# The first layer norm of an attention and FP4-FFN kernel: subtraction on GpSimd, filler matmuls, and a new order of the first scores

## The chip, the cores and the metric

One Trainium2 chip, eight cores. Each core runs the same program on one of the eight sequences of the batch, and no core waits for another. The metric is the device time of one launch in microseconds, that of the slowest core; less is better.

## The reference

For each sequence x of 2048 tokens by 1024 features, in float32:

```python
xn = _layernorm(x)                         # mean and variance over the 1024 features
q, k, v = xn @ Wq + bq, xn @ Wk + bk, xn @ Wv + bv     # 16 query heads, 4 key/value heads, 64 wide
attn = softmax(causal(q / 8 @ k.T))
s = layernorm(attn @ v) * ln_g + ln_b
s = s @ Wo + bo
gate, up = fp4_linear(xn, w_gate), fp4_linear(xn, w_up)   # FP4 with a scale for each 16 values
g = silu(fp4_linear(silu(gate) * up, w_down))             # inner width 2816
out = x + s * g
```

## The kernel before

**Tiling.** Features lie on the partitions: a chunk of 512 tokens is a tile of 128 partitions by 8 by 512 (`XB`). There are four chunks. A projection (`project`, L739) is a group of eight matmuls of 128x128 weights with 512 tokens, accumulated in one bank of PSUM; V's are 256 columns wide. float32 matmuls appear in the trace as two instructions each.

**Order of the work.** The order is written out by hand. Ahead of the main loop stands a start: the norm of chunk 0, then the fourteen projections of `FIRST` (two K, two Q, four V, six Q). The main loop (`BLOCKS`) goes through the attention of 32 pairs of heads and chunks, with the other projections, the quantization of the FFN's weights and the next norms filled in by a planner; the FFN's matmuls follow.

**The first norm.** ScalarE squares the chunk's four pieces (`square(0, i)`), VectorE adds pairs (`first_sums`, L1276), and TensorE sums over the partitions with eight matmuls on a tile of ones (`first_stats`, L694): sums in `X_p[:, 0]`, sums of squares in `X_p[:, 1]`. VectorE's `first_moments` (L1285) makes `mu` (L1287) and the variance (L1289, L1291). `ln_rstd` (L1299) makes the reciprocal root in a chain of one big transpose (L1302), three tiny scalar operations (L1304 to L1308), nine tiny operations with tensors on both inputs (L1311 to L1315, three times) and a transpose out (L1317). `first_apply` (L1329) then subtracts `mu` (L1334) and multiplies by `rstd` (L1336), for each quarter of the chunk in turn; each multiplication raises `nm_v`. The first projection waits for `nm_v` ahead of each pair of its matmuls. SyncE stores the normed chunk (`xn_d[0]`) once `nm_v` is 4. GpSimd has nothing between a small memset and the casts of K and Q that wait for the first evictions.

**The projections.** A group of `FIRST` is evicted by ScalarE (`evict`, L947), which also issues the load of the weight tile two groups ahead (`next_w`, L942). With the groups n = 4 to 13 go pieces of the quantization: `absolutes` and `squares` on ScalarE (`follow`, L1052), `pieces` on VectorE (L1238). A weight unit is loaded, quantized and stored in place, in three buffers, so the load of unit 3 waits for the store of unit 0.

**The first scores.** A row's maximum must be known before its exponential, so `score` (L717) computes logits once in bf16 into `X_p`, ScalarE copies them (`score_copy`, L976, L982) and VectorE takes maxima (`row_max`, L1348). `X_p` is one buffer: each user waits until the last one was copied (`x_free`, L687). In the order of its users the statistics of chunk 1 (`ln_stats(1)`, copied by `stats_copy(1)`, L990, L994) stand ahead of the eight scores of the first two head pairs, and behind these the transpose of the maxima (`max_rows(0)`, L733). The scores follow the groups n = 8 to 13 of `FIRST`:

```python
            project(g, pj_bank(g), {})
            if n >= 8:
                for _ in range(spread(8, 6, n - 8)):
                    score(*early.pop(0))
```

`spread(8, 6, i)` (L61) gives 1, 1, 2, 1, 1, 2: two scores stand one behind the other at n = 10 and at n = 13. The first logits of the main loop wait for `max_cols(0)` (L1371, L1373), behind the last `row_max` of them and the copy of the transposed maxima (`max_copy`, L984, L988).

Of the kernel before, what the change touches and what calls it, by code (L numbers as in the profile page):

```python
# [52 lines left out]
def spread(total, n, i):  # L53

    return (i + 1) * total // n - i * total // n
# [242 lines left out]
def build_nc():  # L298
# [41 lines left out]
    def sem(nm):  # L340
        return cx.enter_context(nc.semaphore(nm))
# [113 lines left out]
    rm_v = sem("rm_v")  # L455
    cs_v = sem("cs_v")
    mu_v = sem("mu_v")
    mn_v = sem("mn_v")
    lb_v = sem("lb_v")
    ln_v = sem("ln_v")  # L460
# [24 lines left out]
    def pj_bank(g):  # L485

        n = PJ_NO[g]
        b = n % 4 if n < len(FIRST) else 3
        return ps[:, b * 512:b * 512 + 512]
# [128 lines left out]
    def pool_prog(gp):  # L618
        def cast_k(c):
            for r in range(2):  # L620
                gp.wait_ge(pj_a, PJ_NO["K", c, r] + 1)
                gp.tensor_copy(kb_t[:, r, c * 512:(c + 1) * 512], k_t[:, r, c * 512:(c + 1) * 512]).then_inc(kb_g, 1)

        def cast_q(pair):
            c, p = divmod(pair, NP)
            gp.wait_ge(pj_a, PJ_NO["Q", c, p] + 1)
            if pair >= 2:
                gp.wait_ge(x_pe, X_SC[pair - 2])
            gp.tensor_copy(qb_t[pair % 2], QA[c % 2][:, p, :]).then_inc(qb_g, 1)

        def load_x(c):
            last = PJ_NO["Q", c - 2, 7]
            gp.wait_ge(pj_pe, max(last, PJ_NO["V", c - 2, 3]) + 1)
            gp.wait_ge(xn_out[c % 2], 16)
            for i in range(4):
                gp.dma_start(out=XB[c % 2][:, 2 * i:2 * i + 2, :],
                             in_=xT[:, 2 * i:2 * i + 2, c * 512:(c + 1) * 512]).then_inc(x_in[c][i], 16)

        gp.memset(zero, 0.0).then_inc(cs_v, 1)
        def add_bias(g):  # L640
            _, c, t = g
            gp.wait_ge(pj_a, PJ_NO[g] + 1)
            gp.tensor_tensor(v_t[:, 4 * c + t, :], v_t[:, 4 * c + t, :], bv_t, ALU.add).then_inc(vv_g, 1)

        cast_k(0)
        cast_q(0)
        cast_q(1)
        gp.wait_ge(c_in, 9 * 16)
        for t in range(4):
            add_bias(("V", 0, t))  # L650
        for blk, (pair, b) in enumerate(BLOCKS):
            if b == 0 and pair % NP == 6 and pair + 2 < PAIRS:
                cast_k((pair + 2) // NP)
            if b == 0 and pair + 2 < PAIRS:
                cast_q(pair + 2)
            if b < 2:
                for e in range(2):
                    g = 2 * blk + e
                    off = 128 * (2 * b + e)
                    gp.wait_ge(e_a, g + 1)  # L660
                    pr = probs[g % 4][:, :, off:off + 128]
                    gp.affine_select(pr, pr, pattern=[[0, 2], [1, 128]], compare_op=ALU.is_ge, fill=0.0,
                                     base=0, channel_multiplier=-1).then_inc(mk_g, 1)
            if blk - 1 in FILL and FILL[blk - 1][0] == "V":
                add_bias(FILL[blk - 1])

            if blk in (1, 17):
                load_x(2 + blk // 17)

        def load_unit(k):  # L670
            if k - 3 >= NPRE:
                gp.wait_ge(ud_out[k % 3], 16 * own(k - 3))
            else:
                gp.wait_ge(u_out[k % 3], 16 * own(k - 3))
            gp.dma_start(out=u_view(k), in_=u_dram(k, False)).then_inc(ud_in[k % 3], 16)

        for k in range(NPRE, NPRE + 3):
            load_unit(k)
        for k in range(NPRE, len(WUNITS)):
            gp.wait_ge(u_v, k + 1)  # L680
            gp.dma_start(out=u_dram(k, True), in_=u_view(k)).then_inc(ud_out[k % 3], 16)
            if k + 3 < len(WUNITS):
                load_unit(k + 3)


    def pe_prog(pe):
        def x_free(u):  # L687
# [3 lines left out]
            elif X_NO[u] > 1:  # L691
                pe.wait_ge(x_a, X_NO[u] - 1)

        def first_stats():  # L694

            for i in range(4):
                pe.wait_ge(fx_v, 2 * i + 1)
                pe.matmul(X_p[:, 0, :], ones, xa[:, i, :], start=(i == 0), stop=(i == 3))
                pe.wait_ge(fx_v, 2 * i + 2)
                ins = pe.matmul(X_p[:, 1, :], ones, QA[0][:, 2 * i, :], start=(i == 0), stop=(i == 3))  # L700
            ins.then_inc(x_pe, 1)

        def ln_stats(L):
            x_free(("N", L))
# [12 lines left out]
        def score(pair, s):  # L717

            c, p = divmod(pair, NP)
            qt, kc = sc_tile(c, s)  # L720
            w = width(c, s)
            x_free(("S", pair, s))
            if s == 0:
                pe.wait_ge(qb_g, pair + 1)
                pe.wait_ge(kb_g, 2 * (c + 1))
            for h in range(2):
                r = slice(64 * h, 64 * h + 64)
                ins = pe.matmul(X_p[:, h, 0:w], qb_t[pair % 2][r, qt * 128:qt * 128 + 128],  # L728
                                kb_t[r, p % 2, kc * 512:kc * 512 + w], start=True, stop=True,
                                tile_position=(64 * h, 0))  # L730
            ins.then_inc(x_pe, 1)
# [7 lines left out]
        def project(g, bank, at):  # L739
            kind, c, o = g  # L740
            if kind == "V":
                pe.wait_ge(wv_in, 16)
                for i in range(8):
                    ins = pe.matmul(bank[:, 0:DKV], XB[c % 2][:, i, o * 128:o * 128 + 128], wv_t[:, i, :],  # L744
                                    start=(i == 0), stop=(i == 7))
                    if i == 7:
                        ins.then_inc(pj_pe, 1)
                    if i == 3 and "f" in at:
                        score(*at["f"])
                return  # L750
            w = w_tile(g)
            src = QA[c % 2] if kind == "O" else XB[c % 2]
            for i in range(8):
                if g == FIRST[0] and i % 2 == 0:
                    pe.wait_ge(nm_v, i // 2 + 1)
                ins = pe.matmul(bank, w[:, i, :], src[:, i, :], start=(i == 0), stop=(i == 7))  # L756
                if i == 7:
                    ins.then_inc(pj_pe, 1)
                if i == 3 and "f" in at:
                    score(*at["f"])  # L760
# [65 lines left out]
        for n, g in enumerate(FIRST):  # L826
            if n == 8:
                ln_stats(1)
            if n >= 4:
                evicted(FIRST[n - 4])  # L830
            project(g, pj_bank(g), {})
            if n >= 8:
                for _ in range(spread(8, 6, n - 8)):
                    score(*early.pop(0))
        pe.wait_ge(c_in, 9 * 16)
        pe.wait_ge(cs_v, 2)
        max_rows(0)
# [79 lines left out]
    def act_prog(ac):  # L917
# [72 lines left out]
        def stats_copy(L):  # L990
            ac.wait_ge(x_pe, X_NO["N", L] + 1)
            if L > 0:
                ac.wait_ge(nm_v, 4 * L)
            ac.activation(muvar, X_p, AF.Copy, scale=1.0 / 1024.0).then_inc(x_a, 1)  # L994
# [75 lines left out]
        for n, g in enumerate(FIRST):  # L1070
            if n < 4:
                square(1, n)
            evict(g)
            if n >= 8:
                if n == 8:
                    stats_copy(1)
                for _ in range(spread(8, 6, n - 8)):
                        score_copy(*early.pop(0))
            if n == 3:
                follow(0)  # L1080
            if n >= 4 and n < 8:
                follow(EARLY_PIECES[n - 3])
            if n == 8:
                follow(EARLY_PIECES[0])
            if n >= 11:
                follow(EARLY_PIECES[n - 6] if n < 14 else 0)
# [86 lines left out]
    def dve_prog(ve):  # L1173
# [110 lines left out]

        def first_moments():  # L1285
            ve.wait_ge(x_pe, X_NO["N", 0] + 1)
            ve.tensor_single_scalar(mu, X_p[:, 0, :], 1.0 / 1024.0, ALU.mult)  # L1287
            ve.drain()
            ve.tensor_tensor(rstd, mu, mu, ALU.mult)  # L1289
            ve.drain()  # L1290
            ve.scalar_tensor_tensor(var, X_p[:, 1, :], 1.0 / 1024.0, rstd, ALU.mult, ALU.subtract).then_inc(mu_v, 1)  # L1291
# [37 lines left out]
        def first_apply():  # L1329

            for i in range(4):
                t = XB[0][:, 2 * i:2 * i + 2, :]
                ve.drain()
                ve.tensor_tensor(t, t, mu.unsqueeze(1).broadcast_to([128, 2, 512]), ALU.subtract)  # L1334
                ve.drain()
                ve.tensor_tensor(t, t, rstd.unsqueeze(1).broadcast_to([128, 2, 512]), ALU.mult).then_inc(nm_v, 1)  # L1336

# [216 lines left out]
```

## Time and profile before

| | us |
|---|---|
| median of 3 runs | 3296.82 (3276.6 to 3297.55) |
| the profiled execution | 3300.3 |
| its slowest core's span (core 2) | 3298.7 |
| spans of the eight cores | 3269.6 to 3298.7 |
| busy on that core: PE, VectorE, ScalarE, GpSimd | 3215.5, 1791.8, 1015.7, 160.3 |

The span is that from a core's first instruction to its last; the time of the execution is 1.6 us longer. PE is TensorE's matmuls, PEld its weight loads, DVE VectorE, ACT ScalarE, POOL GpSimd, SP SyncE. PEclk is the clock granted to TensorE as a share of 2.4 GHz.

### The profile page before, as it was taken

What the parts mean: (1) busy time and instruction counts of PE and PEld (TensorE: products, weight loads), DVE (VectorE), ACT (ScalarE), POOL (GpSimd) and SP (SyncE); (2) the same over time, 40 slices, a digit from 0 to 9 for tenths busy, and PEclk for the clock granted to TensorE, in tenths of its full rate; (3) what the DMA queues carried; (4) which work ended last, traced back from release to release, by engine and by line L of the source; (5) the groups of instructions that cost most, each with busy time, mean ns of one, the idle gap of its engine ahead of it and who ended that gap; (6) DMA issues with size and microseconds to landing.
All of it is one profiled execution on the core that took longest, in us unless ns stands there. A gap on an engine that the chain in (4) does not pass through costs nothing.

```text
span 3298.7 us, 38201 instructions; the slowest of 8 cores (3269.6 to 3298.7 us)
## 1 busy us (share of the span) xinstructions
PE 3215.5 (97%) x12172; PEld 1364.5 (41%) x12172; DVE 1791.8 (54%) x3140; ACT 1015.7 (31%) x1329; POOL 160.3 (5%) x277
## 2 busy tenths in 40 slices
PE   7899999999999999999999999999999999999999
PEld 3343433343333333344444444444444444444444
DVE  5666777776777774155366666556666300435000
ACT  2344554665566775422111111111111000111000
POOL 0111100010000000000010001000000000000000
PEclk9889999999999999999999999999999999999999
DMA  5222123201221011124343234541222322223432
GB/s 165 90 77 61 42 81 93 84 27 52 90 96 59 27 36 46 61 70 140 111 147 130 77 120 139 185 136 66 76 78 87 121 99 77 77 71 110 128 114 88
DMA packets 83619, 299.76 MB, mean 91 GB/s; under 512 B 10080, under 2 KB 10464, under 8 KB 78688
## 3 DMA queue, kind: packets, MB, share of 16 engines
q1 hardware_dynamic: 58336, 215.53, 19.8%
q10 hardware_dynamic: 14976, 46.14, 4.8%
q0 software_dynamic: 10112, 35.66, 3.1%
q8 instruction: 102, 1.67, 0.2%
q14 instruction: 93, 0.76, 0.1%
HBM read 241.71 MB, written 55.57 MB: 90 GB/s over the span
## 4 chain that ended last, share of the span: by engine, by line
PE 93%; ACT 3%; issue 1%; DVE 1%; DMA 1%; DVEq 0%; ACTq 0%; POOL 0%; SPq 0%; POOLq 0%
PE ps L894 37%; PE ps L908 18%; PE ps L756 15%; PE ps L798 7%; PE ps L775 6%; PE ps L819 3%; PE ps L728 2%; ACT mem L982 2%; PE ps L779 2%; PE ps L744 1%; ACT mem L1031 0%; DMA mem<-wu 0%; PE ps L737 0%; DMA mem<-wq 0%; DMA mem<-xT 0%
## 5 line engine op out<-in xcount | busy, mean ns | idle before, releaser
L894 PE MATMUL ps<-mem 128*128 128x512 f32 x2816 | 1209.5, 592 | 0.0
L894 PEld LDWEIGHTS ps<-mem 128*128 128x128 f32 x2816 | 535.0, 190 | 673.9 <-issue 673.9
L908 PE MATMUL ps<-mem 128*128 128x512 f32 x1408 | 604.8, 592 | 0.0
L756 PE MATMUL ps<-mem 128*128 128x512 f32 x1152 | 530.0, 615 | 11.2 <-DVE mem L1336 10.1
L1021 ACT ACTIVATE mem<-mem 128x1024 bf16<-128x1024 f32 (+2 forms) x156 | 139.1, 892 | 1004.6 <-DVE mem L1209 1004.6
L908 PEld LDWEIGHTS ps<-mem 128*128 128x128 f32 x1408 | 267.5, 190 | 336.7 <-issue 336.7
L756 PEld LDWEIGHTS ps<-mem 128*128 128x128 f32 x1152 | 219.2, 195 | 300.6 <-issue 299.7
L1479 DVE TENSOR_TENSOR mem<-mem,ps 128x512 f32<-128x512 f32 x88 | 60.4, 686 | 472.2 <-PE ps L894 440.6
L982 ACT ACTIVATE mem<-ps 128x1024 bf16<-128x1024 f32 (+2 forms) x320 | 286.4, 895 | 69.7 <-PE ps L728 64.3
L775 PE MATMUL ps<-mem 64*128 64x512 f32 (+3 forms) x1280 | 295.0, 540 | 2.4 <-DVE mem L1373 1.6
L1031 ACT ACTIVATE mem<-ps 128x1024 f32<-128x1024 f32 (+1 forms) x320 | 279.4, 899 | 50.9 <-PE ps L779 42.8
L798 PE MATMUL ps<-mem 128*32 128x512 f32 (+3 forms) x2560 | 273.1, 545 | 1.1 <-issue 0.2
L1144 ACT ACTIVATE mem<-ps 128x512 f32<-128x512 f32 x120 | 70.4, 587 | 557.0 <-PE ps L908 390.9
L1486 DVE TENSOR_TENSOR mem<-mem 128x512 f32<-128x512 f32 x32 | 22.2, 694 | 397.9 <-ACT mem L1144 397.9
L1221 DVE SCALAR_TENSOR_TENSOR mem<-mem 128x1024 f32<-128x1024 bf16 (+2 forms) x156 | 159.4, 1022 | 34.9 <-ACT mem L1021 21.4
L1233 DVE SCALAR_TENSOR_TENSOR mem<-mem 128x1024 f32<-128x1024 f32 (+2 forms) x156 | 160.4, 1028 | 21.8 <-ACT mem L982 7.5
L1227 DVE SCALAR_TENSOR_TENSOR mem<-mem 128x1024 f32<-128x1024 bf16 (+2 forms) x156 | 159.9, 1025 | 12.2 <-issue 0.4
L1209 DVE SCALAR_TENSOR_TENSOR mem<-mem 128x1024 f32<-128x1024 f32 (+2 forms) x156 | 159.7, 1024 | 11.6
L728 PE MATMUL ps<-mem 64*128 64x512 bf16 (+3 forms) x640 | 115.4, 354 | 50.2 <-ACT mem L982 42.0
L819 PE MATMUL ps<-mem 128*32 128x512 f32 (+3 forms) x1280 | 156.6, 540 | 0.0
L1181 DVE TENSOR_TENSOR mem<-mem 128x512 f32<-128x512 f32 (+1 forms) x240 | 132.5, 552 | 36.7 <-ACT mem L1014 10.8
L775 PEld LDWEIGHTS ps<-mem 64*128 64x128 f32 x1280 | 120.3, 192 | 69.9 <-issue 61.9
(98 smaller groups left out, 1889.5 us busy)
## 6 DMA issues: line engine op xcount, KB each, us to landing
mem<-wgq SPq DMA_DIRECT2D x88, 512.0 KB, 3.7
mem<-wuq SPq DMA_DIRECT2D x88, 512.0 KB, 4.7
mem<-wdq SPq DMA_DIRECT2D x32, 1408.0 KB, 7.6
mem<-wq ACTq DMA_DIRECT2D x32, 512.0 KB, 4.3
mem<-wo ACTq DMA_DIRECT2D x32, 512.0 KB, 4.3
mem<-wg SPq DMA_DIRECT2D x18, 512.0 KB, 3.9
mem<-wu SPq DMA_DIRECT2D x18, 512.0 KB, 3.9
wgq<-mem SPq DMA_DIRECT2D x18, 512.0 KB, 2.7
```

Of the source, the lines that this page charges most:

```text
L728: ins = pe.matmul(X_p[:, h, 0:w], qb_t[pair % 2][r, qt * 128:qt * 128 + 128], kb_t[r, p % 2, kc * 512:kc * 512 + w], start=True, stop=True ...
L756: ins = pe.matmul(bank, w[:, i, :], src[:, i, :], start=(i == 0), stop=(i == 7))
L775: pe.matmul(S_p[e][:, h, off:512], k_t[r, p % 2, kt * 128:kt * 128 + 128], QA[c % 2][r, p, off:512], start=True, stop=False, tile_position ...
L798: ins = pe.matmul(V_p[32 * j:32 * j + 32, off:512], v_t[:, kt, f:f + 32], probs[g % 4][:, j // 2, off:512], start=(b == 0 and e == 0), sto ...
L819: ins = pe.matmul(D_p[32 * j:32 * j + 32, off:512], ones[:, 0:32], probs[g % 4][:, h, off:512], start=(b == 0 and e == 0), stop=last, tile ...
L894: ins = pe.matmul(S_p[gi % 2][:, w, :], GW[gi % 2][:, w, i, :], XB[c % 2][:, i, :], start=(i == 0), stop=(i == 7))
L908: ins = pe.matmul(o_bank(di), DW[di % 2][:, i, :], hq[G_IX[c] % 2][:, i, :], start=(i == 0), stop=(i == NHC - 1))
L982: ac.activation(ring[n % 4][:, :, 0:w], X_p[:, :, 0:w], AF.Copy).then_inc(x_a, 1)
L1031: ac.activation(probs[g % 4][:, :, off:512], S_p[e][:, :, off:512], AF.Exp).then_inc(e_a, 1)
L1209: ve.scalar_tensor_tensor(view, view, DOWN, rs.unsqueeze(1).broadcast_to([128, nt, 128]), ALU.mult, ALU.mult).then_inc(qv_v, 1)
L1227: ve.scalar_tensor_tensor(view, sq_view(j), SQ_BASE, view, ALU.add, ALU.subtract).then_inc(qn_v, 1)
L1233: ve.scalar_tensor_tensor(view, view, -1.0, bm[j % 2].unsqueeze(1).broadcast_to([128, nt, 128]), ALU.mult, ALU.mult).then_inc({"w": u_v, " ...
```

## The change

- `mu` raises a new semaphore `mm_v`. GpSimd waits for it and subtracts `mu` from the four quarters of the first chunk, raising `less_g` for each; VectorE's `first_apply` keeps only the multiplications and waits for `less_g`.
- `first_stats` ends with 24 matmuls of ones by ones, 128 columns each, into the first 128 columns of `V_p`, whose result nobody reads.
- `stats_copy(1)` goes ahead of the eviction of group n = 8.
- The eight first scores go 1, 1, 1, 1, 2, 2 behind the groups n = 8 to 13; the first of each two is issued in the middle of its projection, after the fourth matmul, and copied ahead of that projection's eviction.

```diff
+            gp.wait_ge(mm_v, 1)
+            for i in range(4):
+                t = XB[0][:, 2 * i:2 * i + 2, :]
+                gp.tensor_tensor(t, t, mu.unsqueeze(1).broadcast_to([128, 2, 512]), ALU.subtract).then_inc(less_g, 1)
         cast_k(0)
...
+        def keep_busy(n):
+            for _ in range(n):
+                pe.matmul(V_p[:, 0:128], ones, ones, start=True, stop=True)
...
             ins.then_inc(x_pe, 1)
+            keep_busy(24)
...
-            project(g, pj_bank(g), {})
+            project(g, pj_bank(g), {"f": early.pop(0)} if n >= 12 else {})
             if n >= 8:
-                for _ in range(spread(8, 6, n - 8)):
-                    score(*early.pop(0))
+                score(*early.pop(0))
...
+            if n == 8:
+                stats_copy(1)
+            if n >= 12:
+                score_copy(*early.pop(0))
             evict(g)
             if n >= 8:
-                if n == 8:
-                    stats_copy(1)
-                for _ in range(spread(8, 6, n - 8)):
-                        score_copy(*early.pop(0))
+                score_copy(*early.pop(0))
...
-            ve.tensor_single_scalar(mu, X_p[:, 0, :], 1.0 / 1024.0, ALU.mult)
+            ve.tensor_single_scalar(mu, X_p[:, 0, :], 1.0 / 1024.0, ALU.mult).then_inc(mm_v, 1)
...
-                ve.drain()
-                ve.tensor_tensor(t, t, mu.unsqueeze(1).broadcast_to([128, 2, 512]), ALU.subtract)
+                ve.wait_ge(less_g, i + 1)
                 ve.drain()
                 ve.tensor_tensor(t, t, rstd.unsqueeze(1).broadcast_to([128, 2, 512]), ALU.mult).then_inc(nm_v, 1)
```

## Rows read from the trace of the kernel before

**Rows 1.** The page: busy time, and the chain that ended last by engine.

```profile
PE 3215.5 (97%) x12172; PEld 1364.5 (41%) x12172; DVE 1791.8 (54%) x3140; ACT 1015.7 (31%) x1329; POOL 160.3 (5%) x277
...
PE 93%; ACT 3%; issue 1%; DVE 1%; DMA 1%; DVEq 0%; ACTq 0%; POOL 0%; SPq 0%; POOLq 0%
```

**Rows 2.** Windows: length, PE busy, PEclk, DMA, GB/s; line one core 0, others core 2.

```profile
150.00:200.00 50.00, 49.66 (x266) 0.97 0.40 133
...
85.00:90.00 5.00, 2.55 (x5) 0.51 0.24 94
...
110.00:130.00 20.00, 20.00 (x42) 0.82 0.31 106
150.00:200.00 50.00, 48.84 (x247) 0.81 0.40 126
```

**Rows 3.** Timeline of TensorE, core 2: start, length, instructions, idle before and its releaser.

```profile
17.67 1.02 PE L700 MATMUL ps<-mem 128*128 128x512 f32 x2
28.77 16.68 PE L756 MATMUL ps<-mem 128*128 128x512 f32 x32 [10.08 <-DVE mem L1336]
46.06 13.97 PE L756 MATMUL ps<-mem 128*128 128x512 f32 x32 [0.61 <-DMA mem<-wq]
...
87.45 0.29 PE L728 MATMUL ps<-mem 64*128 64x128 bf16 x2 [5.02 <-ACT mem L994]
...
106.17 0.39 PE L728 MATMUL ps<-mem 64*128 64x512 bf16 x2 [1.73 <-ACT mem L982]
```

**Rows 4.** Timeline of VectorE, core 2.

```profile
18.80 0.69 DVE L1287 TENSOR_SCALAR mem<-ps 128x512 f32<-128x512 f32 x1 [3.12 <-PE ps L700]
19.57 0.69 DVE L1289 TENSOR_TENSOR mem<-mem 128x512 f32<-128x512 f32 x1
...
22.67 0.17 DVE L1311 TENSOR_TENSOR mem<-mem 128x16 f32<-128x16 f32 x1
...
26.10 1.23 DVE L1334 TENSOR_TENSOR mem<-mem 128x1024 f32<-128x1024 f32 x1
27.40 1.23 DVE L1336 TENSOR_TENSOR mem<-mem 128x1024 f32<-128x1024 f32 x1
...
35.26 1.23 DVE L1336 TENSOR_TENSOR mem<-mem 128x1024 f32<-128x1024 f32 x1
```

**Rows 5.** Timeline of GpSimd and VectorE, core 2, where they meet once.

```profile
64.12 0.73 POOL L643 TENSOR_TENSOR mem<-mem 128x256 f32<-128x256 f32 x1 [2.19 <-ACT mem L952]
74.16 1.64 POOL L643 TENSOR_TENSOR mem<-mem 128x256 f32<-128x256 f32 x1 [4.46 <-ACT mem L952]
...
73.99 1.23 DVE L1227 SCALAR_TENSOR_TENSOR mem<-mem 128x1024 f32<-128x1024 bf16 x1
75.31 1.57 DVE L1233 SCALAR_TENSOR_TENSOR mem<-mem 128x1024 f32<-128x1024 f32 x1
```

**Rows 6.** Windows of core 2 by single microseconds, TensorE alone.

```profile
24.00:25.00 1.00, 0.00 (x0) 0.50 1.00 295
33.00:34.00 1.00, 1.00 (x3) 0.56 0.27 111
```

**Rows 7.** Groups of weight loads by shape, core 2.

```profile
L756 PEld LDWEIGHTS ps<-mem 128*128 128x128 f32 x1152 | 219.2, 195 | 300.6 <-issue 299.7
```

**Rows 8.** The chain that ended last, core 2, the span's start.

```profile
38.66 7.26 DMA mem<-wq
```

**Rows 9.** Timeline of ScalarE, core 2.

```profile
83.33 1.06 ACT L1014 ACTIVATE mem<-mem 128x1024 f32<-128x1024 f32 x1 [9.30 <-DMA mem<-wu]
...
85.50 0.68 ACT L960 ACTIVATE mem<-ps,mem 128x512 f32<-128x512 f32 x1
86.07 1.02 ACT L994 ACTIVATE mem<-ps 128x1024 f32<-128x1024 f32 x1
```

**Rows 10.** TensorE, core 2, from the last projection of `FIRST` to the first logits.

```profile
131.87 0.37 PE L728 MATMUL ps<-mem 64*128 64x384 bf16 x2
...
137.71 2.08 PE L775 MATMUL ps<-mem 64*128 64x512 f32 x4 [1.59 <-DVE mem L1373]
```

More of the change, by code:

```diff
@@ L457, in build_nc @@
     mu_v = sem("mu_v")
+    mm_v = sem("mm_v")
+    less_g = sem("less_g")
     mn_v = sem("mn_v")
```

## Prediction

> **What bounds the kernel now.** I read the page first. TensorE is busy for 97% of the span and holds 93% of the chain that ended last [rows 1], so a microsecond saved on TensorE's way at the start shortens the whole, and a microsecond saved elsewhere does not. The change touches only the first 140 us, so the second view is TensorE's timeline there, for its gaps and what ended them. On core 2, the slowest, there are four: 10.08 us between the statistics and the first projection, ended by VectorE's multiplication L1336; 0.61 us for a weight tile; 5.02 us ahead of the first score, ended by the copy of the statistics L994; and 1.73 us between the two scores that stand together [rows 3]. Behind the last projection the same pair stands at n = 13, and from its first score to the first logits TensorE needs 5.84 us, most of them idle [rows 10]. Together that is under 24 us, 0.7% of the time: a bound for all that the change can bring. The third view is the granted clock by windows. Core 2 is 25 us longer than core 0 because from 110 to past 200 us it ran at 0.81 to 0.82, where core 0 had 0.97 [rows 2]. The runs of before, 3276.6 and twice some 3297, look like the same two cases.
>
> **The first norm.** `mu` is ready at 18.80 + 0.69 = 19.49 [rows 4]. Before, the four subtractions of 1.23 us stood between the multiplications on VectorE; the first multiplication ended at 28.63, the fourth at 36.49. Taking them away, with nothing else changed, would give multiplications every 1.30 us from 26.10, ending at 27.33 to 31.23.
>
> What GpSimd's subtraction costs is not in the trace: no GpSimd operation of 1024 elements a partition is. The nearest row is its addition of 256, with two float32 inputs, 0.73 us alone [rows 5]. The whole of that times four is 2.92 us, the upper bound; as a lower bound I take 1.23 us, what VectorE needs for this very operation. The row where it had to wait tells more: one such addition began at 74.16 and took 1.64 us, to 75.80, beside a VectorE operation with two tensor inputs that ran to 75.22. Behind that end it needed 0.58 us. So some 0.15 us of the 0.73 is start-up and 0.58 goes by size: 4 x 0.58 = 2.3 us, plus 0.15, or 2.4 us for the subtraction. I take 2.3 us from one to the next.
>
> The same rows show what decides the case. GpSimd's addition was held until VectorE's L1227 was through, and VectorE's next operation L1233, with two tensor inputs too, took 1.57 us in place of 1.23, as if held until GpSimd was through. The two engines do not run such operations side by side, and neither is interrupted. The change puts 4 x 2.3 us of GpSimd exactly beside VectorE's chain to `rstd`, with nine tiny operations of two tensor inputs in it, and that chain is on TensorE's path.
>
> Step by step: VectorE's L1289 has the two inputs and runs from 19.57 to 20.26, so the first subtraction works from 20.3 to 22.6. L1291 and the transpose L1302 have one input in SBUF and pass beside it; L1311, due at 22.67, meets the second subtraction, which starts at 22.6. It waits until 24.9 and gets in ahead of the third; the next waits for the third, the one after for the fourth. The subtractions end at 20.3 + 9.2 + three slots of some 0.15, about 29.9. Three of nine operations are then done or due; from the third to the end of the chain VectorE needed 2.9 us before (the nine, 0.25 apart, begin at 22.67, the third at 23.17, and what needs `rstd` can start at 26.10 [rows 4]). `rstd` is ready at 32.8, 6.7 us late, and all four waits for `less_g` have long been met. The multiplications end at 34.1, 35.4, 36.7 and 38.0.
>
> A rule of the Trainium skill bears on this: SBUF — State Buffer, section on SBUF's two separate sides, says that VectorE and GpSimd share a pair of ports as an exclusive lock, held for a whole instruction, and counts VectorE's fast modes with one input among the claimants. By that, the three tiny operations L1304 to L1308 would wait as well and use up the gaps between subtractions, which would move `rstd` 0.7 us further back. No row here shows such an operation beside GpSimd.
>
> **TensorE in the gap.** The filler has 24 x 2 = 48 instructions of 128 columns. Those of 512 columns go at 13.97/32 = 0.437 us each [rows 3], so by columns 0.109 us, 5.2 us in all; a weight load is 0.195 us [rows 7], and if loads set the pace it is 9.4 us; one after the other, 14.6 us. I take 9.4, as the columns no longer cover the load: from 18.7 to 28.1. At either end it is over (23.9, 33.3) before the first multiplication ends at 34.1, so it delays nothing itself; if the norm were ready at 27.33, the middle value would cost 0.8 us.
>
> It does not reach its end either. Before, the last statistics ended at 18.69 [rows 3]; the clock was 0.50 by 24, and back to 1.00 within the 34th microsecond, some 4.9 us after matmuls began [rows 6], and over the 5.02 us gap ahead of the first score it fell too, to 0.51 [rows 2]. From 28.1 to 34.2 are 6.1 us, so I expect 1.2 GHz again as the projection starts. Before, this cost nothing: the pieces came every 2.62 us, the last at 36.49, and the projection ended at 38.6 [rows 8], two matmuls behind it. Now the pieces come every 1.30 us and the clock counts in full: 4.9 us at half rate do 4.9/3.46 = 1.42 of the four pairs (0.865 us a matmul at full rate, 13.97/16, 1.73 a pair), the other 2.58 take 4.5 us, and the projection ends at 34.2 + 9.4 = 43.6, not 38.6: **+5.0 us**. At full rate it would be +2.5.
>
> **Behind it.** The load of `wq` issued at the first eviction took 7.26 us because the 2 MB store of the normed chunk had just been issued, 2.2 us ahead [rows 8, 4]. Now that store is 5.6 us ahead and mostly done: the 0.61 us wait goes, **-0.6**. ScalarE's and VectorE's work up to 83 us is released by evictions and moves with TensorE, and so does the store and reload of a weight unit that holds ScalarE until 83.33 [rows 9].
>
> **The statistics' copy** goes from behind the eviction L960 to ahead of it: 86.07 - 85.50 = 0.57 us, **-0.6**. The 5.02 us gap stays at about 4.4, for what holds ScalarE is the landing of the weight unit, which the change does not touch. The eviction is 1.0 us later, which nobody awaits for four groups; the load of the next weight tile goes with it, and has a projection of 7 us to land in.
>
> **The scores.** The pair at n = 10 is parted: **-1.7**. At n = 12 and 13 the first score comes 3.5 us ahead of the second, time for its copy. Behind the last projection, core 2 took 137.71 - 131.87 = 5.84 us to the first logits. After the change: eviction and copy of the last score end 2.1 us behind it (0.53 to the eviction, 0.58 to the copy, 1.02), VectorE's maximum 1.6 us later, `max_cols` 0.4: 4.2 us, **-1.6**. On core 0 that last gain falls away, since the copy of the transposed maxima waits there for a weight unit; it would be 0. The scores in mid-projection add no instruction.
>
> **Sum** for core 2: 5.0 - 0.6 - 0.6 - 1.7 - 1.6 = +0.5 us. The profiled execution's 3300.3 would become 3300.8; against the median 3296.8 that is 3297.3.
>
> **The rivals.**
> *A: the stretch at 0.81 is missing* in the median run, whatever the change does to the start. For it: one of three runs of before was 3276.6, and core 0 has no such stretch. Against: the profiled execution and two runs have it. Core 0's sum is 5.0 - 0.6 - 0.6 - 1.7 = +2.1, so 3276.6 + 2 = 3278.7. The Trainium skill, TensorE: Matmul & The Clock Gate, in its part on the clock gate, ties a 13/16 clock to several cores of a die in dense matmuls at once; here cores 2 and 3 alone show it.
> *B: the engines do not hold each other up*, as when tiny operations slip through. For it: only one meeting is in my rows, of large operations. The projection starts at 27.4 at full clock and ends at 34.4, -4.2; with the other terms -8.1, 3288.7. Against: L1233's 0.34 us.
> *C: slower, as the subtraction is longer*, 2.92 us each. Then `rstd` comes 4 x 0.6 = 2.4 us later still and the sum is +2.9, 3299.7. It decides from 2.2 us each: below that the sum is negative. Against: the 0.15 us of start-up that need not be paid four times.
> *D: the filler keeps the clock up* (at 14.6 us it would): -2.5 from the sum, 3294.8. It needs matmuls and loads strictly one after the other, unlike anything in TensorE's other stages.
>
> **How the numbers follow.** Forecast 0.50, A 0.18, B 0.12, C 0.10, D 0.10. The range goes from 3271, A with some of B's gain, to 3303, C on top of the profiled execution's 3300.3. A measurement of this kernel can tell about 1% from no change, which is 33 us, more than all gaps of the start together; only A and B together with a run below all shown would reach it. So faster 0.02, same 0.96, slower 0.02.
>
> **What would show it.** In the profile after: GpSimd's four operations of about 2.4 us, alternating with L1311, L1313, L1315, each recorded long or late; `rstd` near 33; four L1336 in a row, 1.30 apart; TensorE idle some 6 us behind the filler and at 0.50 clock as the projection starts. I am wrong if L1336 first ends near 27 to 28 us, or if the projection starts at full clock, or if the gap ahead of the first score changes by more than a microsecond.

## The result, and the profile after

The changed kernel took 3277.74 us (median of 22 executions), the kernel before 3300.69 (22 too). The ratio is 0.9954, 95% interval 0.9936 to 0.9973: within the 1% that I had called no difference, but faster beyond its interval, and not by the half microsecond slower that I forecast. My 3297.3 was wrong, although the start, where all four edits are, went almost as I had it. The profiled execution took 3276.9 us, on its slowest core 3275.3. Some executions of either kernel meet a much longer disturbance of whole dies, and the ratios leave these out.

VectorE and GpSimd on core 2, timeline (start, length, instruction, idle before and its releaser), against [rows 4]:

```profile
18.81 0.69 DVE L1298 TENSOR_SCALAR mem<-ps 128x512 f32<-128x512 f32 x1 [1.36 <-PE ps L710]
...
21.94 0.59 DVE L1315 TENSOR_SCALAR mem<-mem 128x16 f32<-128x16 f32 x1
22.60 2.23 DVE L1317 TENSOR_SCALAR mem<-mem 128x16 int32<-128x16 int32 x1
24.91 2.22 DVE L1319 TENSOR_SCALAR mem<-mem 128x16 int32<-128x16 int32 x1
27.21 2.22 DVE L1322 TENSOR_TENSOR mem<-mem 128x16 f32<-128x16 f32 x1
29.50 0.18 DVE L1324 SCALAR_TENSOR_TENSOR mem<-mem 128x16 f32<-128x16 f32 x1
...
32.66 5.17 DVE L1346 TENSOR_TENSOR mem<-mem 128x1024 f32<-128x1024 f32 x4
```

```profile
19.66 9.74 POOL L650 TENSOR_TENSOR mem<-mem 128x1024 f32<-128x1024 f32 x4 [18.39 <-DVE mem L1298]
```

`mu` is ready at the same moment as before. Then four operations on 16 elements, 0.17 us each before, last 0.59, 2.23, 2.22 and 2.22 us: each is held until one of GpSimd's four subtractions is through (they end at 29.40, 2.3 us apart). The first operation behind `rstd` starts at 32.66 where it started at 26.10, and `rstd` is 6.6 us late.

TensorE on the same core, against [rows 3]:

```profile
18.53 5.52 PE L702 MATMUL ps<-mem 128*128 128x128 f32 x48
34.03 30.10 PE L767 MATMUL ps<-mem 128*128 128x512 f32 x64 [9.99 <-DVE mem L1346]
...
91.81 0.29 PE L739 MATMUL ps<-mem 64*128 64x128 bf16 x2 [5.28 <-ACT mem L1004]
...
108.77 0.34 PE L739 MATMUL ps<-mem 64*128 64x384 bf16 x2
109.04 7.13 PE L767 MATMUL ps<-mem 128*128 128x512 f32 x16
116.11 0.39 PE L739 MATMUL ps<-mem 64*128 64x512 bf16 x2
```

The filler lasts 5.5 us and leaves as long a gap behind it, 9.99 us, as there was before. The projection starts at 0.50 clock, as the windows show:

```profile
32.00:34.00 2.00, 0.00 (x0) 0.50 0.36 145
34.00:36.00 2.00, 1.97 (x3) 0.50 0.07 27
```

The wait for `wq` is gone and so is the stop of 1.73 us between two scores. Behind the last projection there are still two waits, of 1.99 and 2.47 us. The gap ahead of the first score is 5.28 us, not the 4.4 of the forecast. ScalarE, core 2, against [rows 9]; its first eviction starts at 44.00 (39.05 before):

```profile
43.62 0.33 ACTq L931 DMA_DIRECT2D mem<-wq  x1
...
88.27 1.06 ACT L1024 ACTIVATE mem<-mem 128x1024 f32<-128x1024 f32 x1 [10.15 <-DMA mem<-wu]
...
90.44 1.01 ACT L1004 ACTIVATE mem<-ps 128x1024 f32<-128x1024 f32 x1
```

So where did 22 us come from? The spans by core say it. Before, six cores had 3269.6 to 3274.0 us and two, which are neighbours, 3296.3 and 3298.7. After, all eight have 3269.0 to 3275.3, the same two among them:

```profile
core 2: 3275.3 us, clock 0.995
core 3: 3272.1 us, clock 0.994
```

And the windows of core 2 (length, PE busy, PEclk, DMA, GB/s) against [rows 2]:

```profile
110.00:130.00 20.00, 20.00 (x52) 1.00 0.45 154
...
150.00:200.00 50.00, 48.67 (x274) 1.00 0.49 148
```

The stretch at 0.81 is not there, and the undisturbed cores did not become shorter. It is so in the other executions too. Of the 13 of the kernel before that met no longer disturbance, 12 were at 3295.7 to 3301.6 and one at 3276.6; of 14 such of the changed one, 13 were at 3276.0 to 3280.2 and one at 3305.4.

### The profile page after: what moved, and what is told of

It is laid out like the page before. It is cut to its first block, busy times and chain, and to the rows that moved or that the text cites. A ratio compares the mean times of both kernels' runs of the same rounds, so it can differ in the third digit from the quotient of the medians.

```text
span 3275.3 us, 38298 instructions; the slowest of 8 cores (3269.0 to 3275.3 us)
## 1 busy us (share of the span) xinstructions
PE 3195.8 (98%) x12220; PEld 1361.8 (42%) x12220; DVE 1793.6 (55%) x3136; ACT 1014.8 (31%) x1329; POOL 169.6 (5%) x281
## 4 chain that ended last, share of the span: by engine, by line
PE 92%; ACT 3%; DVE 2%; issue 1%; DMA 1%; DVEq 1%; ACTq 0%; POOL 0%; SPq 0%; POOLq 0%
PE ps L904 37%; PE ps L918 18%; PE ps L767 15%; PE ps L809 7%; PE ps L786 6%; PE ps L830 3%; PE ps L739 2%; ACT mem L992 2%; PE ps L790 1%; PE ps L755 1%; DMA mem<-wu 1%; ACT mem L1041 0%; DMA wgq<-mem 0%; DMA mem<-xT 0%; PE ps L748 0%
## 5 line engine op out<-in xcount | busy, mean ns | idle before, releaser
L809 PE MATMUL ps<-mem 128*32 128x512 f32 (+3 forms) x2560 | 269.8, 539 | 1.1 <-issue 0.4
L830 PE MATMUL ps<-mem 128*32 128x512 f32 (+3 forms) x1280 | 153.1, 529 | 0.0
L1378 DVE TENSOR_REDUCE mem<-mem 128x2 f32<-128x1024 bf16 (+3 forms) x128 | 143.6, 1122 | 10.0 <-issue 0.7
```

Source lines behind the costliest of these rows:

```text
L809: ins = pe.matmul(V_p[32 * j:32 * j + 32, off:512], v_t[:, kt, f:f + 32], probs[g % 4][:, j // 2, off:512], start=(b == 0 and e == 0), sto ...
L830: ins = pe.matmul(D_p[32 * j:32 * j + 32, off:512], ones[:, 0:32], probs[g % 4][:, h, off:512], start=(b == 0 and e == 0), stop=last, tile ...
```

## How the experiments are read

Span and mean granted clock of each core are known for every execution, which gives two measures better than the median. One is the mean span of *undisturbed* cores (mean clock above 0.9915), taken against the kernel before on the same chip: it holds what the edits do to the work, and kernels that were run on two chips gave the same difference within 0.4 us. The other is how many pairs of neighbouring cores (0 and 1, 2 and 3, and so on; the two always went together) had *the stretch*: mean clock near 0.986, span some 22 us longer. A die with a pair beyond 3310 us is left out of the count of pairs. Counts by executions take those below 3335 us. The experiments were run on five chips, on each of them beside the kernel before.

The expectations name theories of which part removes the stretch: F the filler, G the subtraction on GpSimd, D the later start that it brings, S the parted scores, C the earlier copy of the statistics. Theories T and P (or A) say that any shift, or only several parts together, would do.

| chip | kernel | undisturbed cores, against before on the chip, us | pairs with the stretch |
|---|---|---|---|
| 1 | before | 3271.9 | 17 of 118 |
| 1 | e1 filler only | +0.3 | 1 of 30 |
| 1 | e2 subtraction only | +4.1 | 2 of 44 |
| 1 | e3 copy and order | -3.5 | 3 of 40 |
| 1 | e4 all but the filler | +0.7 | 0 of 40 |
| 2 | before | 3271.3 | 41 of 94 |
| 2 | e5 idle memset | -0.4 | 20 of 38 |
| 2 | e6 order only | -2.8 | 13 of 36 |
| 2 | e7 two quarters on GpSimd | -0.6 | 5 of 30 |
| 2 | e8 all, 64 filler matmuls | -2.0 | 7 of 34 |
| 3 | before | 3270.9 | 12 of 90 |
| 3 | e9 all | +1.2 | 0 of 14 |
| 3 | e10 all but the subtraction | -2.6 | 1 of 44 |
| 3 | e11 5 us delay | +5.4 | 6 of 40 |
| 3 | e12 subtraction only | +4.5 | 5 of 38 |
| 4 | before | 3271.6 | 15 of 112 |
| 4 | e13 copy only | -0.5 | 9 of 44 |
| 4 | e14 copy and order | -3.2 | 3 of 44 |
| 4 | e15 all | +1.1 | 0 of 40 |
| 4 | e16 filler only | +0.7 | 6 of 42 |
| 5 | before | 3271.7 | 3 of 80 |
| 5 | e17 order only | -2.6 | 0 of 32 |
| 5 | e18 all but the order | +2.9 | 0 of 38 |

## The experiments: what the parts cost

**Filler only (e1).** The edit `keep_busy(24)` alone.

> The kernel before plus only the 24 filler matmuls. On a core without the stretch at 0.81 clock the span stays within 1 us of before (about 3273), since the first projection is paced by its pieces at 28.7 us. Theory F (the filler, by keeping TensorE drawing current in the gap, prevents the stretch at 0.81 that cores 2 and 3 show from 111 us): most runs 3276 to 3278. Theory S (the parted score pair prevents it) and theory G (the later start by GpSimd's work prevents it): most runs 3296 to 3301, like before.

Undisturbed cores +0.3 us. Ratio 0.9976 (0.9943 to 1.001). On core 7:

```profile
19.64 5.52 PE L696 MATMUL ps<-mem 128*128 128x128 f32 x48
29.84 16.80 PE L761 MATMUL ps<-mem 128*128 128x512 f32 x32 [4.69 <-DVE mem L1341]
```

Even with 4.69 us of idleness behind the filler, the windows show 0.50 from 30 to 34 us. The clock is no help here anyway, as the pieces set the pace.

**Subtraction only (e2, again as e12).** The edits with `mm_v`, `less_g` and L1334.

> The kernel before plus only GpSimd's subtraction, with VectorE waiting for it. The first multiplication ends near 34 us instead of 28.6 and the first projection near 43.6 instead of 38.6; the wait for wq goes: cores without the stretch are 4.4 us longer than before, some 3277. Theory G: the stretch is gone and the runs are 3279 to 3282. Theories F and S: the stretch stays and the runs are 3300 to 3306.

> The kernel before plus only GpSimd's subtraction, as in e2, beside the other three on one chip. Undisturbed cores at 3276.0. Theories G and D: the share of pairs with the stretch is well under that of the kernel before. If it takes all four parts together: it is that of the kernel before.

Undisturbed cores +4.1 and +4.5 us; ratios 0.9994 (0.9966 to 1.0022) and 1.0015 (0.9981 to 1.005). The term was forecast at 5.0 - 0.6 = 4.4. In e2's trace VectorE is held exactly as after the change. The stretch: theory G, which e2 seemed to support with 2 pairs of 44, fell with e12's 5 of 38 against 12 of 90 before.

**How it grows with the number of subtractions (e7).**

```diff
-        for i in range(4):
+        for i in range(2):
...
-                ve.wait_ge(less_g, i + 1)
+                if i < 2:
+                    ve.wait_ge(less_g, i + 1)
+                else:
+                    ve.drain()
+                    ve.tensor_tensor(t, t, mu..., ALU.subtract)
```

> The kernel before, with GpSimd subtracting only the first two quarters and VectorE the last two. Theory L (lock: one engine is held for a whole operation of the other): two tiny operations of VectorE last to the end of a subtraction, the first multiplication starts near 28.5 us instead of 26.1 + 1.3 = 27.4, not near 32.7, and the projection ends 0 to 1 us later than before: undisturbed cores 3271.9 to 3272.6, against 3276.0 with all four on GpSimd. Rival (a fixed cost of GpSimd's work or of the new waits, whatever the number): near 3276.

Core 3, in VectorE's timeline:

```profile
17.80 0.69 DVE L1293 TENSOR_SCALAR mem<-ps 128x512 f32<-128x512 f32 x1 [1.35 <-PE ps L706]
...
20.93 0.58 DVE L1310 TENSOR_SCALAR mem<-mem 128x16 f32<-128x16 f32 x1
21.58 2.23 DVE L1312 TENSOR_SCALAR mem<-mem 128x16 int32<-128x16 int32 x1
23.89 0.17 DVE L1314 TENSOR_SCALAR mem<-mem 128x16 int32<-128x16 int32 x1
...
27.52 2.54 DVE L1345 TENSOR_TENSOR mem<-mem 128x1024 f32<-128x1024 f32 x2
```

Two subtractions, two operations held (0.58 and 2.23 us), and the third, L1314, is back at 0.17. From `mu`'s start to the first multiplication's are 9.7 us here, 8.6 before and 13.85 with four: each of the further two costs the chain 2.1 us. So the cost grows with the number of subtractions and is not a fixed one. The undisturbed cores came out 0.6 us shorter than before, a little better than the 0 to 1 us longer that I had expected. The ratio is 0.9934 (0.9894 to 0.9974). The median, 3315.21, lies between an execution with the stretch and one of 3327.89, in which cores 0 to 3 had it twice, as shown below.

**A delay without GpSimd (e11).** Nine multiplications of 400 elements ahead of `ln_rstd`, to unused memory.

> The kernel before with nine idle multiplications of 400 elements on VectorE ahead of the reciprocal root, some 5 us, and nothing on GpSimd: the first projection starts 5 us later, its pieces still 2.6 us apart. Undisturbed cores 3271.9 + 5 - 0.6 = 3276.3. Theory D (the lateness of the first projection alone lowers the share of pairs with the stretch): the share is as low as with the subtraction on GpSimd. Theory G: it is that of the kernel before.

They took 5.78 us, and undisturbed cores were 5.4 longer, ratio 1.0017 (0.9981 to 1.0054): a delay of the first norm passes through to the end almost whole. Theory D fell, with 6 pairs of 40.

**A filler that reaches the projection (e8).** `keep_busy(64)` in the changed kernel.

> The changed kernel with 64 filler matmuls instead of 24: at 0.115 us an instruction they end 14.7 us behind the statistics, under 1 us ahead of the first projection. Theory W (the clock is lost in the 10 us that TensorE still idles behind 24): the projection starts at full clock, takes 6.9 us instead of 9.6, and undisturbed cores are 2.5 us shorter than the changed kernel's 3272.8, so 3270.3. Rival (another limit holds the projection): no change. Theory F of the stretch: it is rare here too.

Core 2, timeline and window:

```profile
17.21 14.46 PE L702 MATMUL ps<-mem 128*128 128x128 f32 x128
32.73 17.83 PE L767 MATMUL ps<-mem 128*128 128x512 f32 x41 [1.07 <-DVE mem L1346]
```

```profile
32.00:34.00 2.00, 1.27 (x3) 1.00 0.13 51
```

Now the projection starts at full clock and its first eviction's load is issued at 39.92, 7.2 us behind its start, where the changed kernel needed 43.62 - 34.03 = 9.6. The undisturbed cores are 2.0 us shorter than before on that chip, some 3.1 shorter than the changed kernel's +1.1; 2.5 was expected. So 24 matmuls were too few for what they were put there to do. The ratio is 1.0002 (0.9957 to 1.0047), for on this chip the stretch was in every execution of the kernel before and in 7 of 8 of this one.

**All but the filler (e4), all but the subtraction (e10).**

> The changed kernel without the 24 filler matmuls. The first projection starts at the same 34 us at 0.50 clock, so cores without the stretch keep the changed kernel's span, 3269 to 3275. Theory F: the stretch comes back and the runs are 3296 to 3302. Theories S and G: it stays away and the runs are 3276 to 3278.

> The changed kernel with the subtraction left on VectorE: filler, statistics' copy and order only. The parts add up, so undisturbed cores are 3271.9 + 0.3 - 3.5 = 3268.7. Theory G (the subtraction on GpSimd is what lowers the share of pairs with the stretch): the share is that of the kernel before. Theory T (any shift lowers it): the share is as low as with the whole change.

e4: +0.7 us, ratio 0.9968 (0.994 to 0.9997). It fits: the filler at this length buys nothing. Its 0 of 40 pairs speak against theory F, that the filler is needed. e10: -2.6 us (-3.2 expected), ratio 0.9966 (0.9937 to 0.9995), the gain of copy and order without the subtraction's cost.

**The statistics' copy (e13), the order (e6), and both (e3, e14).**

> The kernel before plus the statistics' copy ahead of the eviction and the new order of the first scores. Cores without the stretch are 2.3 us shorter (0.6 by the copy, 1.7 by the parted pair at n = 10), some 3271. Theory S: the stretch is gone and the runs are 3273 to 3276. Theories F and G: it stays and the runs are 3294 to 3299.

> The kernel before plus only the new order of the first scores. Undisturbed cores 2.9 us shorter than before (3269.0): -1.7 for the pair at n = 10 and -1.2 behind the last projection; the statistics' copy had the other 0.6 of the 3.5 that both gave together. Theory S (TensorE's stop of 1.7 us at about 105 us and the restart behind it call the stretch at 111 us): hardly any run shows it. If order and copy do not matter for it, about every second run does.

> The kernel before plus only the statistics' copy ahead of the eviction, which shortens the 5 us gap ahead of the first score. Undisturbed cores 0.6 us shorter than before. Theory C (the gap ahead of the first score and the restart behind it call the stretch, which starts 6 to 20 us behind the restart; the earlier copy lowers its chance): the share of pairs with the stretch is under half of that of the kernel before. Theory A (it takes filler, copy and order together, or none does it): the share is that of the kernel before.

> Copy and order together as in e3, beside the copy alone. Undisturbed cores 3.5 us shorter than before. Theory C: the share of pairs with the stretch is as low as with the copy alone. If it takes the filler too: it is that of the kernel before.

The copy alone: -0.5 us, ratio 1.0002 (0.9967 to 1.0037). The order alone: -2.8 us, ratio 0.9997 (0.9965 to 1.0029). Both: -3.5 and -3.2 us, ratios 0.9966 (0.9938 to 0.9993) and 0.9946 (0.9921 to 0.9972). The forecast had -2.3 for both in a core without the stretch; what I missed is behind the last projection, where I had given core 0 nothing. e3's core 1 goes from the last score at 126.50 to the first logits at 132.13:

```profile
126.50 0.39 PE L728 MATMUL ps<-mem 64*128 64x512 bf16 x2
128.89 0.30 PE L737 MATMUL ps<-mem 128*128 128x128 f32 x1 [1.99 <-ACT mem L981]
132.13 2.08 PE L775 MATMUL ps<-mem 64*128 64x512 f32 x4 [2.94 <-DVE mem L1373]
```

On the undisturbed cores copy and order together are the best of all kernels tried: 3268.4 us, against 3271.6 for the kernel before and 3272.8 for the changed one on the fourth chip.

## The experiments: what removes the stretch

**Is it chance, or the rebuilt kernel? (e5)** One idle memset added on GpSimd at 1 us.

> The kernel before plus one small memset on GpSimd at 1 us, to memory that nobody uses: a rebuilt kernel with the same timing. Cores without the stretch at 0.81 keep 3271.9. Theory T (the stretch needs the exact alignment of the kernel before, and any rebuild or shift breaks it): hardly any run shows it. Theory P (it hangs on what TensorE does in the start, which this leaves alone): about every second run shows it, as with the kernel before.

Some pair had it in all 9 executions below 3335 us, as in all 24 of the kernel before: ratio 0.9975 (0.9938 to 1.0011). A rebuild does not remove it. But the chips differ far more than the kernels do: 17 of 118 pairs before on the first chip, 41 of 94 on this one, 3 of 80 on the last.

**The changed kernel again (e9, e15), the filler again (e16).**

> The changed kernel again, on the same chip as the next three. Undisturbed cores at 3272.8. The point is the share of pairs of cores with the stretch at 0.81 clock, against the kernel before in the same runs: well under half of it, whichever part is the cause.

> The changed kernel, beside the others on one chip. Undisturbed cores 0.9 us longer than before. Both theories: the share of pairs with the stretch is under half of that of the kernel before. If it is not, the result's 22 us came from the chips and the moment, not from the change.

> The filler alone as in e1, beside the others on one chip. Undisturbed cores within 0.6 us of before. Theory F (the filler lowers the chance of the stretch): the share of pairs with it is under half of that of the kernel before. Theory C: it is that of the kernel before.

e9, whose ratio has no interval (two undisturbed executions), and e15, ratio 0.9975 (0.995 to 1.0001), have 0 pairs of 54, the kernel before on the same two chips 27 of 202; by executions it is 0 of 11 (two of them e9's) against 17 of 39. So the effect of the whole change, 1 of 14 against 12 of 13 in the result, came again on two more chips. e16 has 6 of 42, ratio 0.9995 (0.996 to 1.003): theory F fell too.

Where does it begin? Here are TensorE of core 2 in e13 (copy only), its windows, and the same of core 6 in e16 (filler only):

```profile
105.91 0.39 PE L728 MATMUL ps<-mem 64*128 64x512 bf16 x2 [1.73 <-ACT mem L982]
```

```profile
110.00:111.00 1.00, 1.00 (x3) 0.82 0.56 156
```

```profile
107.34 0.39 PE L733 MATMUL ps<-mem 64*128 64x512 bf16 x2 [1.73 <-ACT mem L987]
```

```profile
111.00:112.00 1.00, 1.00 (x3) 1.00 0.00 0
112.00:113.00 1.00, 1.00 (x3) 0.87 0.94 115
```

The clock falls 4.1 and 5.0 us behind the restart from the stop of 1.73 us at n = 10. So it does in the kernel before, where core 2 restarts at 106.17 [rows 3] and shows:

```profile
110.00:112.00 2.00, 2.00 (x5) 0.87 0.04 14
112.00:114.00 2.00, 2.00 (x5) 0.81 0.55 137
...
268.00:270.00 2.00, 2.00 (x6) 0.86 0.00 0
270.00:272.00 2.00, 1.93 (x14) 1.00 0.00 0
```

That is 4.4 us behind the restart, and the stretch ends some 159 us later, in the 270th microsecond. This is what theory S would have: the pair of scores that the change parts is where the stretch is called. The place alone does not show it. In the same traces the fall also comes 18.6 to 19.3 us behind the moment at which the clock was full again after the 5 us gap ahead of the first score, which is as steady an interval, and the undisturbed cores have the same stop and no fall.

On the second chip it begins earlier. In e6's core 4, with the order changed:

```profile
94.00:96.00 2.00, 2.00 (x7) 0.98 0.00 0
96.00:98.00 2.00, 2.00 (x7) 0.81 0.25 61
```

There no stop stands ahead of it but the 4.9 us gap before the first score, behind which the clock is full again from 91 or 92 us; core 2 in e5 and core 0 in e8, on the same chip, fall at 96.0 to 96.3 us as well. The order leaves that gap alone, and on that chip it did not help: in all 10 executions of e6 below 3335 us some pair had the stretch. The 0.36 of its pairs against 0.44 before tells nothing. There the stretch comes at yet another place, which the change does not touch. In e5, core 0 is at full clock from 152 us and falls here:

```profile
662.44 1.10 PE L707 MATMUL ps<-mem 128*128 128x512 f32 x2 [2.61 <-DVE mem L1275]
```

```profile
670.00:671.00 1.00, 1.00 (x14) 0.96 0.00 0
671.00:672.00 1.00, 1.00 (x14) 0.81 0.00 0
```

It lasts to 830 us, 160 us again, and begins 8.4 us behind a stop of 2.61 us. In e7, cores 0 to 3 have both, one from 95 or 96 us and one from 694 or 695 to 855, and spans of 3316 to 3318 us. So a count of pairs holds stretches of more than one place, and a pair that is 45 us longer can be one with two stretches; the rule of 3310 us leaves such dies out.

**Order alone, and all but the order, on a fifth chip (e17, e18).**

> The kernel before plus only the new order of the first scores, on another chip than e6. Undisturbed cores 2.9 us shorter than before. Theory S (on most chips the stretch at 0.81 is called by TensorE's stop of 1.7 us at n = 10, as it begins 5 to 6 us behind it in every trace of such a chip): the share of pairs with the stretch falls from some 0.14 to 0.03. If order and copy are needed together, or filler and subtraction help: it stays above 0.10.

> The changed kernel with the old order of the first scores: filler, subtraction and the statistics' copy only. Undisturbed cores 2.9 us longer than the changed kernel, 3275.7. Theory S: the share of pairs with the stretch is that of the kernel before, some 0.14. If the other three parts are what removes it: under 0.05.

These two were to settle it and did not. The chip showed the stretch in 3 of 80 pairs of the kernel before, so that 0 of 32 and 0 of 38 are no news. The spans are: -2.6 us with the order alone, +2.9 without it; ratios 0.9983 (0.9956 to 1.0011) and 1.0003 (0.9987 to 1.002).

**What the counts say together.** On chips 1, 3 and 4, the kernels with the new order (e3, e4, e9, e10, e14, e15) had the stretch in 7 of 222 pairs, those with the old one (e1, e2, e11, e12, e13, e16) in 29 of 238, the kernel before in 44 of 320: 0.03 against 0.12 and 0.14. By executions below 3335 us it is 3 of 47 against 18 of 51 and 29 of 65. Each of filler, subtraction, copy and delay alone was in the group with the old order, and e12, e11, e13 and e16 had 26 of 164 pairs on chips where the kernel before had 27 of 202. The difference stands on these two chips, 3 and 4: 4 of 142 pairs with the new order, 26 of 164 with the old one, or 2 of 31 executions against 16 of 36. On the first chip there is none: e3 and e4, with the new order, had 3 of 80 pairs, e1 and e2, with the old one, 3 of 74, and the kernel before 17 of 118.

What stays open: all kernels with the new order on these chips had the copy too, so that the order alone is supported by e13 (the copy alone: 9 of 44) and fits the place, and is not shown in a count of its own. Copy and order without either of the others had 6 of 84, with filler or subtraction 1 of 138; that filler or subtraction add something is possible, and e1 and e2 on the first chip speak for it. On the second chip e7 and e8 had 5 of 30 and 7 of 34 pairs where the kernel before had 41 of 94, and I have no cause for it. And why the clock falls just there, and on some chips more than on others, no run tells.

## Why the prediction was wrong, step by step

- *What bounds the kernel*: that all four gaps together are an upper bound of some 24 us for what the change can bring. That bound counted TensorE's idle time alone. The change moved the granted clock for 159 us behind the start as well. I had read the 25 us of core 2 and treated them as a property of the execution, "whatever the change does to the start", in rival A, and so gave them no term in the sum. This is the step that failed. The 22 us are those of the stretch (25 in the profiled execution), and 3278.7, rival A's time, is within 1 us of the result; its chance of 0.18 stood for luck, and what came was an effect: 12 of 13 executions with the stretch before and 1 of 14 after, 17 of 39 and 0 of 11 when both were run again on two chips. Which part of the change brings it stays open, as said above; order and copy together are the likeliest.
- *The start without the stretch*: +2.1 us forecast for core 0 (the +0.5 was core 2's, with the stretch), +1.1 and +1.2 measured on undisturbed cores in e15 and e9.
- *The lock*: right, but for where it began. Subtractions of 2.3 us each; `rstd` at 32.6 for 32.8, the first multiplication's end at 33.9 for 34.1, the projection's at 43.6 for 43.6. The alternation began three operations earlier than I drew it: L1315 to L1319, with one tensor input each, are held too. By the rule of the Trainium skill (SBUF — State Buffer, two separate sides), which counts VectorE's fast modes with one input among the lock's claimants, the trace agrees: 2.23 and 2.22 us for two operations of 0.17. It did not show as 0.7 us more: at the end of the fourth subtraction one of the nine operations was through in place of my three, which is 0.5 us more, and that end came at 29.4, half a microsecond ahead of my 29.9.
- *Rival B* (no hold): refuted by the four long rows. *Rival C* (2.92 us a subtraction): refuted, four took 9.74 us. *Rival D* (the filler keeps the clock up): refuted, the projection started at 0.50.
- *The filler*: 5.5 us, not 9.4. A weight load is recorded with 0.19 us still, but the instructions follow at 0.115, the pace of the columns, my lower end. So the gap stayed at 9.99 us, and e8 shows that a longer filler is worth some 3 us.
- *The cold projection*, +2.5 of the +5.0: right, 9.6 us from start to end against 9.4.
- *The gap ahead of the first score*: 4.4 us forecast, 5.28 measured on core 2, within the microsecond that I had allowed. The copy did come ahead of the eviction (90.44 and 91.34), but the landing of `wu` that holds ScalarE moved by 4.9 us (83.33 to 88.27) where the end of the projection ahead of the gap moved by 4.1, and I had them move together.
- *Wait for `wq`*: gone as forecast. *The copy*: -0.5 in e13 for -0.6. *The scores*: -2.6 and -2.8 measured; -1.7 was forecast on a core like core 0, where I had called the gain behind the last projection nothing; on core 2 -3.3 was forecast.

## What to carry to other kernels

When one core of eight is longer than the others and its granted clock is lower, find in the windows where the clock fell, what TensorE did just before, and whether the same core keeps its clock in other executions. A change that moves TensorE's own time by 1 us went here with 22 us of clock behind it, so the idle time that a change can remove is no bound for its effect. Compare edits of a few microseconds by the mean span of the undisturbed cores, and always beside the old kernel on the same chip, since the median here jumps by 22 us with the chip. Work given to GpSimd was not free for VectorE here, though VectorE's operations had 16 elements: long operations beside a chain of tiny ones on the critical path cost the chain 6.6 us with four of 2.3 us, and 2.1 us for each of the last two. Of the kernels tried, copy and order with the subtraction left on VectorE is the one to keep (3268.4 us on undisturbed cores, ratio 0.9946 in e14).

## What the runs showed of the hardware

- A stretch at a granted clock of 0.81, neither of the two levels 1.2 and 2.4 GHz, came between dense matmuls and lasted 158 to 162 us in the traces that have it: from 110.0 to 112.5 us on, 4.1 to 5.3 us behind the restart from a stop of 1.7 us (before, e13, e16), and on the second chip from 95 to 96 us (e5, e6, e7, e8) or from 671 and 694 us (e5, e7). Only cores 4 and 5 of e7 differ, at 0.81 from 33 or 35 us to 238. That a stop calls it is not shown. It came to neighbouring cores in pairs and not always to a die: in the profiled execution of before to cores 2 and 3 alone. The Trainium skill, TensorE: Matmul & The Clock Gate, part on the clock gate, describes a peak-current limiter at 13/16 of the clock that takes a whole die once three cores run dense matmuls and holds while the load lasts; the value agrees, the pairs and the end in the middle of dense work do not.
- How often differs by chip: 0.04 to 0.44 of the pairs for one and the same kernel.
- VectorE's operations of 16 elements, 0.17 us alone, take 2.2 us beside a GpSimd subtraction, and 48 matmul instructions of 128 columns with a weight load each follow at 0.115 us though each load is recorded with 0.19.
